# Rewritten routing of layer 1, spread over more of the attention over heads

## The chip, the cores and the metric

The kernel runs on one core of one Trainium2 chip. The metric is device time in microseconds of that core. TensorE (PE) does matmuls and transposes, VectorE (DVE) and ScalarE (ACT) work on what lies in PSUM and SBUF, GpSimd (POOL) here scales, and issues the indirect transfers that scatter and gather rows, and SyncE (SP) issues the ordinary transfers. TensorE's granted clock is given as a share of its full 2.4 GHz.

## The reference

A decoder of two layers on 16 tiles of 128 tokens with 256 channels, all float32. Layer 0: linear attention, cross attention, a mixture of 8 experts. Layer 1: causal attention, an attention over the 16 heads of each single token, and a mixture of 32 experts and 8 zero experts, of which each token takes 6. The change touches the last two:

```python
score = jnp.einsum('bsid,bsjd->bsij', Q, K) / np.sqrt(HEAD_DIM)   # heads i, j of one token
attn = jnp.einsum('bsij,bsjd->bsid', softmax(score), V).reshape(b, s, D_MODEL)
x = x + attn @ Wo + bo

x = layernorm(x)                                  # then the mixture, added to x again
scores = softmax(x @ classifier_weight.T)         # 40 experts
_, topk_idx = top_k(scores + e_score_correction_bias, 6)
topk_w = take_along_axis(scores, topk_idx) * 2.5
out = x * (sum of the weights of experts 32 to 39)
for e in range(32):
    gate, up = split(x @ gate_up[e].T)
    out += routed_w[e] * (silu(gate) * up @ down[e].T)
```

## The kernel before

The 16 tiles form four token groups of four tiles (`TG` = 4). `decoder` runs its parts as blocks with a barrier between them. Those in question are `head_attention`, `dispatch` and `silu_blocks`.

**head_attention** (lines 774 to 1301) runs 16 steps n = 4 g + s, a quarter of a group each. The order of the work on each engine is written out by hand. In a step TensorE computes scores of the next step but needs all exponentials of the step before, ScalarE takes the exponentials (L1139) with the negated row maxima that VectorE finds (`largest`, L990), VectorE inverts the sums (`inverse`, L994), POOL scales by them in two halves (`scale`, L949, two instructions each), TensorE turns the result and weighs the values. One PSUM bank, `mx`, is shared by all other products; the list `USES` says in which order: turned values `vt`, the projections `k`, `q`, `v` and `o` in two halves each, the turned input `t`, and of the routing `r` (normed rows turned), `l` (logits) and `c` (counts).

Routing of one group of tokens runs through helpers: the norm (`norm_stats` L64 to L68 and `norm_apply` L74 on VectorE, `norm_pool` L85 to L87 on POOL), turning and logits on TensorE, then on VectorE `route_picks` (softmax, the six largest, a mask `sel`, weights; L1920), `route_ranks` (L1940, from counts that TensorE sums, L2026 and L2028), `route_places` (L1948: a place in the list of blocks of 128 rows for each token and pick; the prefix sum over 32 experts is five doublings, a copy and an addition each, L1960 and L1961), `route_settle` (L1981: running sums and who owns a block) and `route_shares` (L2000: the weight of each pick, and the zero experts' share added to the rows). `link` makes each of these operations wait for the one before it. POOL then sends the rows: `route_send` issues one indirect transfer of 128 rows for each tile and pick (L2038), 24 in a group.

Before the change the norm of group 0 stands in steps 6 and 7, of group 1 in steps 10 and 11 (`norm_apply` between the copies, `norm_stats` behind the places); turning behind steps 7 and 11, logits behind 8 and 12, picks behind 9 and 13, counts in the middle of 10 and 14, places at the end of 10 and 14, settling behind 11 and 15, shares behind 12 and 15. The first maximum of the next step stands behind all this in VectorE's queue. POOL sends 5, 6, 6 and 7 transfers of group 0 behind the scales of steps 11 to 14, and 8 of group 1 behind the last.

**dispatch** (L2042 to L2167) sends the other 16 of group 1, routes group 2 in one round of 24 transfers and group 3 in two rounds of 12 (`ROUNDS`), and meanwhile loads the weights of 32 experts (SP, three staging buffers), splits each into a bfloat16 high part (ScalarE, L2142) and low part (VectorE, L2104).

**silu_blocks** (L2170 on) computes 64 pairs of blocks. POOL gathers the results back, 6 transfers for each of 16 tiles (L2241), once the pairs that the tile's round can reach have been stored; the buffers of four tiles are reused, so tile T waits for the sums of tile T - 4. VectorE adds them (`combined`, L2265) beside the pairs, three a pair, from the pair on that a rule by round and tile allows.

Of the kernel before, what the change touches and what calls it, by code (L numbers as in the profile page):

```python
# [5 lines left out]
P = 128  # L6
NT = 16
# [766 lines left out]
def head_attention(nc, K, xs, W, ctx_dram, R, M):  # L774
# [9 lines left out]
    with ExitStack() as ctx:  # L784
# [29 lines left out]
        RB = [norm_buffers(sb, f"route{b}") for b in range(IN_HEADS)]  # L814
        RB[IN_HEADS - 1]["xn"] = M["xn1"]
        L = route_scratch(lambda n, s, d=F32: sb("route_" + n, s, d))
        index_i = sb("index_i", [P, NR1], mybir.dt.int32)
        block_i = sb("block_i", [P, 1], mybir.dt.int32)
        steps_i = sb("steps_i", [P, NT], mybir.dt.int32)
# [8 lines left out]

        USES = [("t", 1, 0), ("t", 1, 1)]
        for n in range(NN):  # L830
# [4 lines left out]
            if s == 2 and g >= 2:  # L835
                USES.append(("c", g - 2, 0))
# [6 lines left out]
            if s == 3 and 1 <= g <= IN_HEADS:  # L843
                USES += [("r", g - 1, 0), ("r", g - 1, 1)]
            if s == 0 and g >= 2:
                USES.append(("l", g - 2, 0))
# [20 lines left out]

        def halves(ap):
            return ap.rearrange("p (a c n) -> p a c n", a=2, c=KC)

        def routed_half(half):
            return L["rxT"][:, :, half * 2 * P:(half + 1) * 2 * P].rearrange("p c (a n) -> p a c n", a=2)

# [6 lines left out]
        def sequences(buf):  # L880
            return buf[:].rearrange("p h (t s) -> p s (h t)", s=NS)

        SHARES = {12: 0, 15: 1}
        SENDS = {11: (0, range(0, 5)), 12: (0, range(5, 11)), 13: (0, range(11, 17)), 14: (0, range(17, TG * TOP1)),
                 15: (1, range(SENT_IN_HEADS))}
# [3 lines left out]
        def _(sp):  # L889
# [55 lines left out]
        def _(pool):  # L945
# [13 lines left out]
            pool.iota(index_i[:], pattern=[[1, NR1]], base=0, channel_multiplier=0).then_inc(MS["iotas"], 1)  # L959
            pool.iota(block_i[:], pattern=[[0, 1]], base=0, channel_multiplier=1).then_inc(MS["iotas"], 1)  # L960
            pool.iota(steps_i[:], pattern=[[P, NT]], base=0, channel_multiplier=0).then_inc(MS["iotas"], 1)
# [7 lines left out]
            for n in range(NN):  # L969
                g, s = n // U, n % U  # L970
                if s == 3 and 1 <= g <= IN_HEADS:
                    norm_pool(pool, MS, RB[g - 1], K, g - 1)
                if s == 3 and g + 2 < NG:
                    bias_pool(pool, S, xs, W["bo"], g + 2)
                if n + 1 < NN:
                    scale(n + 1, 0)
                if s == 1 and g + 2 < NG:
                    norm_pool(pool, S, B, K, g + 2)
                if n + 1 < NN:
                    scale(n + 1, 1)  # L980
                if n in SENDS:
                    k, picks = SENDS[n]
                    pool.wait_ge(MS["placed"], k + 1)
                    route_send(pool, M, k, RB[k]["xn"], picks)

        @block.vector
        def _(dve):
# [20 lines left out]
            def taken(use):  # L1008
# [7 lines left out]
                elif use[0] == "l":  # L1016
                    link(dve, M, dve.tensor_reduce(L["nm"][:], mlg, AX.X, ALU.max, negate=True))
                    op = dve.tensor_tensor(L["sh"][:], mlg, L["nm"][:].unsqueeze(2).to_broadcast([P, TG, NE1]), ALU.add)
# [11 lines left out]
            dve.wait_ge(MS["iotas"], 3)  # L1030
            dve.tensor_copy(M["index"][:], index_i[:])
            dve.tensor_copy(M["blocks"][:], block_i[:])
            dve.tensor_copy(M["steps"][:], steps_i[:])
            for n in ("cnt", "nb", "last", "sofar", "own"):
# [28 lines left out]
            for n in range(NN):  # L1063
# [11 lines left out]
                if s == 3 and 1 <= g <= IN_HEADS:  # L1075
                    norm_apply(dve, MS, RB[g - 1], xs, g - 1)
                if s == 2 and g >= 2:
                    taken(("c", g - 2, 0))
# [4 lines left out]
                if follows:  # L1083
                    inverse(n + 1, 0)
                if s < 3 and g + 1 < NG:
# [11 lines left out]
                if s == 3 and 1 <= g <= IN_HEADS:  # L1097
                    taken(("r", g - 1, 1))
                if s == 0 and g >= 2:
                    taken(("l", g - 2, 0))  # L1100
                if s == 1 and g >= 2:
                    route_picks(dve, M, L, R, g - 2)
                if s == 2 and g >= 2:
                    wait_emptied(dve, ("c", g - 2, 0))
                    route_places(dve, M, L, g - 2)
                if s == 2 and 1 <= g <= IN_HEADS:
                    wait_emptied(dve, ("o", g - 1, 1))
                    norm_stats(dve, MS, RB[g - 1], xs, g - 1)
                if s == 3 and g >= 2:
                    route_settle(dve, M, L, g - 2)  # L1110
                if n in SHARES:
                    route_shares(dve, M, L, xs, RB[SHARES[n]]["xn"], SHARES[n])
# [4 lines left out]
        def _(act):  # L1117
# [8 lines left out]
            def taken(use):  # L1126
# [5 lines left out]
                op.then_inc(S["mx_act"], 1)  # L1132

# [19 lines left out]
            for n in range(NN):  # L1153
# [4 lines left out]
                if s == 1 and g >= 2:  # L1158
                    wait_emptied(act, ("l", g - 2, 0))
                    act.activation(L["ex"][:], L["sh"][:], ACT.Exp).then_inc(MS["exped"], 1)  # L1160
# [16 lines left out]
                if s == 3 and 1 <= g <= IN_HEADS:  # L1177
                    taken(("r", g - 1, 0))

        @block.tensor  # L1180
        def _(pe):
# [13 lines left out]
            def chunk(use):  # L1195
# [8 lines left out]
                if what == "c":  # L1204
                    pe.wait_ge(MS["chosen"], g + 1)
# [1388 lines left out]
```

## Time and profile before

| | us |
|---|---|
| median of 3 runs | 1539.01 (1538.97 to 1539.16) |
| the profiled execution | 1532.38 |
| its span | 1530.5 |
| busy: PE, DVE, ACT, POOL | 1075.3, 852.2, 665.5, 701.1 |

The profile shows one execution; its times are from the span's start. Busy shares of engines are means over stages with different limits, so the views below are cut into stages and steps. A releaser in brackets is what ended the idle time of the engine ahead of an instruction.

### The profile page before, as it was taken

The numbers are of one execution on the slowest core, as the hardware profiler recorded it, in microseconds if no ns is written. First come the engines' busy times: TensorE is split into PE (matmuls) and PEld (weight loads), VectorE is DVE, ScalarE is ACT, GpSimd is POOL, SyncE is SP. The second block draws the span as 40 slices with busy tenths as digits, with TensorE's granted clock in tenths as the row PEclk, the third lists the DMA queues.
The fourth block names the chain that finished last, engine by engine and source line by source line (L and its number), as shares of the span: only waits on it lengthen the run. The fifth ranks groups of instructions, "written<-read, shape, count | busy, mean of one in ns | idle before, by whom it ended". The sixth has DMA issues, their size and how long they took to land. (4 is left out here: it accounts for less than half of the span.)

```text
span 1530.5 us, 28809 instructions
## 1 busy us (share of the span) xinstructions
PE 1075.3 (70%) x8707; PEld 821.8 (54%) x8708; DVE 852.2 (56%) x2106; ACT 665.5 (43%) x2340; POOL 701.1 (46%) x837
## 2 busy tenths in 40 slices
PE   4786788875299999946888847887643013999870
PEld 1454566652288888844666525565532012887750
DVE  1543666645155555524888545666674673556663
ACT  1221677730144545523666606764430313555440
POOL 1776455524588100023766433452574734006675
PEclk9899999965599999976999977999675555999985
DMA  8224333201344111130000052654213735668764
GB/s 284 78 77 136 111 122 119 69 1 55 117 118 148 51 55 41 42 116 14 29 27 14 1 105 53 106 109 67 67 54 107 231 102 169 191 188 247 232 191 123
DMA packets 129949, 159.45 MB, mean 104 GB/s; under 512 B 13840, under 2 KB 106318, under 8 KB 129856
## 3 DMA queue, kind: packets, MB, share of 16 engines
q1 hardware_dynamic: 115008, 119.68, 27.6%
q0 software_dynamic: 14848, 38.59, 8.2%
q8 instruction: 51, 0.84, 0.2%
q14 instruction: 42, 0.34, 0.1%
HBM read 88.72 MB, written 72.88 MB: 106 GB/s over the span
## 5 line engine op out<-in xcount | busy, mean ns | idle before, releaser
L2241 POOL DMA_INDIRECT se_got<-back,m_place x96 | 97.5, 1016 | 133.1 <-DMA back<-se_yr 96.7
L1139 ACT ACTIVATE ha_p<-ha_sc,ha_nm 128x128 f32<-128x128 f32 x256 | 91.3, 396 | 89.8 <-DVE ha_nm L990 54.4
L949 POOL TENSOR_TENSOR ha_p<-ha_p,ha_rz 128x512 f32<-128x512 f32 x64 | 66.3, 1056 | 115.3 <-DVE ha_rz L994 115.3
L1751 DVE TENSOR_TENSOR gb_hb<-gb_ph,sp_b 128x512 f32<-128x512 f32 x92 | 63.6, 692 | 95.7 <-PE gb_ph L1835 93.6
L445 POOL DMA_INDIRECT sa_got<-back_rows,place x32 | 32.8, 1024 | 179.3 <-POOLq L32 170.5
L608 ACT ACTIVATE sa_p<-sa_sc,sa_nm 128x128 f32<-128x128 f32 x256 | 90.8, 389 | 34.4 <-DVE sa_nm L489 32.1
L608 ACT ACTIVATE xa_p<-xa_sc,xa_nm 128x128 f32<-128x128 f32 x256 | 90.8, 390 | 27.0 <-PE xa_tp L693 15.5
L1835 PE MATMUL gb_ph<-gb_xh,sp_wh 128*128 128x256 bf16 x368 | 101.5, 276 | 0.7 <-issue 0.7
L1835 PE MATMUL gb_ph<-gb_xl,sp_wh 128*128 128x256 bf16 x368 | 101.5, 276 | 0.0
L1835 PE MATMUL gb_ph<-gb_xh,sp_wl 128*128 128x256 bf16 x368 | 101.5, 276 | 0.0
L436 POOL TENSOR_TENSOR xa_p<-xa_p,xa_rz 128x512 f32<-128x512 f32 x64 | 65.0, 1042 | 66.6 <-DVE xa_rz L493 66.6
L1785 ACT ACTIVATE gb_hf<-gb_hb 128x512 f32<-128x512 f32 x92 | 57.8, 628 | 75.5 <-DVE gb_hb L1751 75.5
L436 POOL TENSOR_TENSOR sa_p<-sa_p,sa_rz 128x512 f32<-128x512 f32 x64 | 67.0, 1069 | 50.7 <-DVE sa_rz L493 50.5
L2307 ACT ACTIVATE se_yr<-se_py 128x512 f32<-128x512 f32 x64 | 38.2, 597 | 89.5 <-PE se_py L2366 89.5
L2347 PE MATMUL se_pg<-m_wh,se_xh 128*128 x256 | 72.2, 282 | 1.5 <-DVE se_xl L2249 0.7
L2347 PE MATMUL se_pg<-m_wl,se_xh 128*128 x256 | 71.7, 280 | 0.0
L2347 PE MATMUL se_pg<-m_wh,se_xl 128*128 x256 | 71.4, 279 | 0.0
L1849 PE MATMUL gb_py<-sp_wh,gb_hh 128*128 x368 | 70.2, 273 | 0.3 <-DVE gb_hl L1755 0.3
L1849 PE MATMUL gb_py<-sp_wl,gb_hh 128*128 x368 | 70.2, 273 | 0.0
L1849 PE MATMUL gb_py<-sp_wh,gb_hl 128*128 x368 | 70.2, 273 | 0.0
L2038 POOL DMA_INDIRECT sent<-rt_n_xn,m_place x48 | 53.0, 1105 | 33.2 <-DVE m_place L1978 18.9
L1755 DVE TENSOR_TENSOR gb_hl<-gb_hf,gb_hh 128x512 bf16<-128x512 f32 x92 | 65.3, 709 | 0.6 <-ACT gb_hh L1787 0.6
(479 smaller groups left out, 3350.0 us busy)
## 6 DMA issues: line engine op xcount, KB each, us to landing
sent<-sp_zero SPq DMA_DIRECT2D x8, 2048.0 KB, 7.9
se_xr<-sent SPq DMA_DIRECT2D x64, 256.0 KB, 3.1
back<-se_yr SPq DMA_DIRECT2D x64, 256.0 KB, 4.3
rt_stage<-in_L_ffn_w SPq DMA_DIRECT2D x32, 384.0 KB, 4.1
sp_stage<-in_L_ffn_w SPq DMA_DIRECT2D x32, 256.0 KB, 2.7
sp_stage<-in_L_ffn_w POOLq DMA_DIRECT2D x32, 256.0 KB
sent_rows<-sp_zero SPq DMA_DIRECT2D x1, 5888.0 KB, 19.2
gb_xr<-sent_rows SPq DMA_DIRECT2D x23, 256.0 KB, 2.8
```

What stands on the lines that cost most here:

```text
L436: pool.tensor_tensor(p[:, b], p[:, b], rz[:, b, :].unsqueeze(2).to_broadcast([P, 4, P]), ALU.mult).then_inc(S["scaled"], 1)
L608: op = act.activation(p[:, b, j, :], sc[b][:, j, :], ACT.Exp, bias=nm[:, b, j:j + 1], accum_out=z[:, b, j:j + 1])
L949: pool.tensor_tensor(p[:, b], p[:, b], rz[:, b, :].unsqueeze(2).to_broadcast([P, 4, P]), ALU.mult).then_inc(S["scaled"], 1)
L1139: op = act.activation(p[:, b, j, :], sc[b][:, j, :], ACT.Exp, bias=nm[:, b, j:j + 1], accum_out=z[:, b, j:j + 1])
L1751: dve.tensor_tensor(hb[:, u % 2], ph[u % 4][:], b1, ALU.add).then_inc(S["biased"], 1)
L1755: dve.tensor_tensor(hl[:, u % 4], hf[:, u % 2], hh[:, u % 4], ALU.subtract).then_inc(S["lo"], 1)
L1785: act.activation(hf[:, u % 2], hb[:, u % 2], ACT.Gelu_apprx_tanh)
L1835: op = pe.matmul(ph[u % 4][:, j, :], W[w][:, bass.ds(e * 2, 1), at:at + P].rearrange("p a n -> p (a n)"), x[:, m % 4, kc, :], start=(n == ...
L1849: op = pe.matmul(py[m % 2][:, a * C:(a + 1) * C], h[:, u % 4, j, a * P:(a + 1) * P], W[w][:, bass.ds(e * 2 + 1, 1), at:at + C].rearrange(" ...
L2038: pool.indirect_dma_start(out=M["sent"], out_offset=at, in_=xn[:, t, :], in_offset=None, bounds_check=NB1 * P - 1, oob_is_err=False).then_ ...
L2241: pool.indirect_dma_start(out=got[:, t, c, :], out_offset=None, in_=M["back"][0:2 * done[k] * P, :], in_offset=bass.IndirectOffsetOnAxis(a ...
L2347: op = pe.matmul(pg[m % 2][:, a, :], x[:, m % 2, kc, a, :], part(w, es[2 * m + a], kc * C), start=(n == 0), stop=(n == 3 * KC - 1))
```

## The change

- The routing of groups 0, 1 and 2 is taken up in the attention (before: 0 and 1), in smaller parts: `route_picks` becomes `route_shift`, `route_softmax`, `route_choose` and `route_weights`, `route_places` becomes `route_ends`, `route_keys` and `route_places`. VectorE runs one part of a step between the inverses of the two halves (`beside_exponentials`) and one at the step's end (`behind_step`); turning stands behind steps 7 and 12, logits behind 8 and 13, counts behind 10 and 15. Group 2 is normed behind step 15, and turned, with logits, softmax, choosing and weights, behind the loop, ahead of the last output projection.
- POOL sends five transfers of group 0 behind each of steps 12, 13 and 14, the other 9 and six of group 1 behind the last scale, in all 30. `dispatch` sends 66: 18 of group 1 and four rounds of 12, since group 2 too is split.
- The arithmetic of places: a count rounded up to blocks by adding and subtracting a large number instead of a comparison with 16 steps and a sum, the prefix sum by one `tensor_tensor_scan`, and the owners of blocks once at the end instead of in each round. The weights of picks (`route_shares`) for all groups, and the zero experts' shares (`route_zero`) for groups 1 to 3, are computed at the end of `dispatch`.
- Weights: five staging buffers instead of three, and SP issues the first five loads in `head_attention`, behind the third group's y. The low parts on VectorE stand in groups of 4, 2, 2, 4, 4, 4, 3, 3, 3 and 3 between the parts of the routing.
- `silu_blocks`: six rounds, so six limits of the gathers (pairs 28, 40, 46, 52, 58, 64; before 28, 40, 52, 58, 64), and the pairs from which VectorE adds a tile are worked out by a recurrence: 34, 37, 39, 42, 46, 49, 51, 54, 57, 59, 62, 64 for the first twelve tiles (before 32, 35, 38, 41, 44, 47, 50, 53, 56, 59, 62, 65).

```diff
-IN_HEADS, SENT_IN_HEADS = 2, 8
-ROUNDS = [(0, 0, 4), (1, 0, 4), (2, 0, 4), (3, 0, 2), (3, 2, 4)]
+NSTAGE = 5
+SENT_IN_HEADS = 6
+ROUNDS = [(0, 0, 4), (1, 0, 4), (2, 0, 2), (2, 2, 4), (3, 0, 2), (3, 2, 4)]
 # head_attention
+        TURNS, LOGITS, COUNTS = {7: 0, 12: 1}, {8: 0, 13: 1}, {10: 0, 15: 1}
 # SP
+                if g == NG - 1:
+                    for e in range(NSTAGE):
+                        sp.dma_start(M["stage"][:, e, :], w_dram[e]).then_inc(M["w_in"][e], 16)
 # POOL
-                if n in SENDS:
-                    k, picks = SENDS[n]
-                    pool.wait_ge(MS["placed"], k + 1)
-                    route_send(pool, M, k, RB[k]["xn"], picks)
+                if 12 <= n < 15:
+                    pool.wait_ge(MS["placed"], 1)
+                    route_send(pool, M, 0, RB[0]["xn"], range(5 * (n - 12), 5 * (n - 11)))
+            norm_pool(pool, MS, RB[2], K, 2)
+            route_send(pool, M, 0, RB[0]["xn"], picks_of(0)[15:])
+            pool.wait_ge(MS["placed"], 2)
+            route_send(pool, M, 1, RB[1]["xn"], picks_of(1)[:SENT_IN_HEADS])
+            pool.wait_ge(M["scattered"][0], 16 * len(picks_of(0)))
 # DVE
+            def beside_exponentials(n):
+                if n == 6:
+                    norm_stats(dve, MS, RB[0], xs, 0)
+                if n == 9:
+                    route_softmax(dve, M, L, R, 0)
+                if n == 10:
+                    route_choose(dve, M, L)
+                if n == 11:
+                    route_ends(dve, M, L, 0)
+                if n == 12:
+                    route_places(dve, M, L, 0)
+                    norm_apply(dve, MS, RB[1], xs, 1)
+                if n == 13:
+                    route_zero(dve, M, L, R, xs, RB[0]["xn"], 0)
+                if n == 14:
+                    route_softmax(dve, M, L, R, 1)
+                if n == 15:
+                    norm_stats(dve, MS, RB[2], xs, 2)
+            def behind_step(n):
+                if n == 6:
+                    norm_apply(dve, MS, RB[0], xs, 0)
...
+                if n == 10:
+                    route_weights(dve, M, L, 0)
+                    norm_stats(dve, MS, RB[1], xs, 1)
+                if n == 11:
+                    route_keys(dve, M, L, 0)
+                if n == 14:
+                    route_choose(dve, M, L)
+                    route_weights(dve, M, L, 1)
...
+            norm_apply(dve, MS, RB[2], xs, 2)
+            route_round(dve, M, L, 1)
+            taken(("r", 2, 1))
+            taken(("l", 2, 0))
+            route_softmax(dve, M, L, R, 2)
+            route_choose(dve, M, L)
+            route_weights(dve, M, L, 2)
             for half in range(2):
                 taken(("o", NG - 1, half))
+def route_ends(dve, M, L, k):
+    old, now = k % 2, 1 - k % 2
+    cnt, end = M["cnt"][:, now], M["ends"][:, k + 1]
+    link(dve, M, dve.tensor_scalar(L["round"][:], cnt, P / 2 - 0.5, P * 2.0 ** 23, ALU.add, ALU.add))
+    link(dve, M, dve.tensor_scalar(M["cap"][:, now], L["round"][:], P * 2.0 ** 23, None, ALU.subtract))
+    link(dve, M, dve.tensor_tensor(L["new"][:], M["cap"][:, now], M["cap"][:, old], ALU.subtract))
+    link(dve, M, dve.tensor_tensor_scan(end, M["ones"][:], L["new"][:], M["ends"][:, k, NR1 - 1:NR1], ALU.mult, ALU.add))
...
 # dispatch, DVE
+            norm_stats(dve, MS, B, xs, g)
+            for k in FIRST:
+                dve.wait_ge(S["counted"], k - FIRST[0] + 1)
+                link(dve, M, route_ranks(dve, M, L, k, rank, tot[:]))
+                route_round(dve, M, L, k)
+                if k == FIRST[0]:
+                    norm_apply(dve, MS, B, xs, g)
+            low_weights(range(0, 4))
+            dve.wait_ge(S["logits"], 1)
+            route_shift(dve, M, L, lg[:]).then_inc(S["shifted"], 1)
+            route_softmax(dve, M, L, R, g)
+            route_choose(dve, M, L)
+            route_weights(dve, M, L, g)
+            for j, k in enumerate(LAST):
+                dve.wait_ge(S["counted"], k - FIRST[0] + 1)
+                link(dve, M, route_ranks(dve, M, L, k, rank, tot[:]))
+                route_round(dve, M, L, k)
+                low_weights(range(4 + 2 * j, 6 + 2 * j))
+            route_owners(dve, M, before, *owner_scratch)
+            for h in range(1, NG):
+                route_zero(dve, M, L, R, xs, M["xn"][h] if h < g else B["xn"], h)
+                low_weights(range(4 + 4 * h, 8 + 4 * h))
+            for h in range(NG):
+                route_shares(dve, M, h, eq, eq2, sums)
+                low_weights(range(20 + 3 * h, 23 + 3 * h))
 # silu_blocks
+    GATHER, LAG = 2.6, 3
+    back_at, free = [], 0
+    for k in round_of:
+        free = max(free, done[k] + LAG) + GATHER
+        back_at.append(math.ceil(free))
-                ready = sum(m >= done[k] + 4 + 3 * (T - round_of.index(k)) for T, k in enumerate(round_of)) * TOP1
+                ready = sum(m >= b for b in back_at) * TOP1
```

## Rows read from the trace of the kernel before

**Rows 1.** Three stages: us, busy PE, PEld, DVE, ACT, POOL, PEclk, DMA share, GB/s

```profile
882.80:1164.30 281.50, 185.57 (x1612) 132.39 (x1612) 163.69 (x438) 127.73 (x565) 123.14 (x133) 0.81 0.41 81
...
1164.30:1284.60 120.30, 12.50 (x73) 10.97 (x73) 77.87 (x253) 29.36 (x38) 71.14 (x68) 0.51 0.50 165
...
1284.60:1530.50 245.90, 185.65 (x1536) 149.52 (x1536) 135.68 (x288) 107.10 (x257) 102.71 (x97) 0.87 0.64 191
```

**Rows 2.** The same view by steps 6, 7 and 10 to 13 of the attention over heads

```profile
996.01:1006.11 10.10, 9.46 (x94) 6.31 (x93) 7.01 (x14) 6.82 (x35) 4.82 (x5) 1.00 0.43 55
...
1006.11:1020.97 14.86, 9.64 (x101) 7.49 (x101) 10.27 (x28) 9.39 (x37) 10.21 (x12) 0.89 0.57 110
...
1047.07:1063.38 16.31, 12.38 (x107) 8.24 (x107) 10.29 (x36) 6.97 (x34) 2.59 (x3) 0.79 0.32 36
...
1063.38:1084.54 21.16, 9.56 (x96) 7.69 (x92) 14.92 (x54) 8.98 (x36) 8.97 (x9) 0.68 0.32 55
...
1084.54:1097.78 13.24, 9.78 (x102) 8.68 (x101) 7.72 (x23) 7.21 (x34) 8.63 (x9) 0.76 0.50 124
...
1097.78:1116.67 18.89, 13.48 (x101) 10.87 (x100) 11.14 (x22) 7.54 (x35) 10.78 (x11) 0.72 0.11 39
```

**Rows 3.** ScalarE's waits from 996 to 1143 us: total us, times, longest

```profile
ACT ha_p L1139 <- DVE ha_nm L990: 36.1, 8, 8.7
```

**Rows 4.** Timeline inside steps 11 and 12: start, us, engine, line, operation [idle before]

```profile
1072.55 0.66 DVE L990 TENSOR_REDUCE ha_nm<-ha_sc 128x4 f32<-128x512 f32 x1
...
1080.41 0.41 ACT L1139 ACTIVATE ha_p<-ha_sc,ha_nm 128x128 f32<-128x128 f32 x1
...
1084.54 0.82 PE L1247 MATMUL ha_sc<-ha_kd,ha_qd 32*128 32x128 f32 x8
...
1094.49 3.35 PE L2017 MATMUL ha_mx<-_L_ffn_classifier_weight,ha_route_rxT 128*128 128x40 f32 x16
```

**Rows 5.** Timeline of POOL behind the last step: last scale, last transfer

```profile
1129.03 2.58 POOL L949 TENSOR_TENSOR ha_p<-ha_p,ha_rz 128x512 f32<-128x512 f32 x2 [0.31 <-DVE ha_rz L994]
...
1149.96 0.97 POOL L2038 DMA_INDIRECT sent<-m_xn,m_place  x1 [0.31 <-issue]
```

**Rows 6.** POOL's drain at the end of the block: ns min/median/max, start

```profile
L784 POOLq DRAIN  x1: 13189/13189/13189, 1141.0 to 1141.0; - x1
```

**Rows 7.** Groups of instructions in dispatch: busy us, mean ns | idle before, releasers

```profile
L2038 POOL DMA_INDIRECT sent<-rt_n_xn,m_place x48 | 53.0, 1105 | 33.2 <-DVE m_place L1978 18.9 <-issue 14.2
...
L2104 DVE TENSOR_TENSOR m_wl<-rt_stage,m_wh 128x768 bf16<-128x768 f32 x32 | 30.1, 957 | 24.3 <-ACT m_wh L2142 24.2
...
L2038 POOL DMA_INDIRECT sent<-m_xn,m_place x16 | 15.6, 975 | 4.8 <-issue 4.8
...
L87 POOL TENSOR_TENSOR rt_n_rs<-rt_n_ve,half 128x4 f32<-128x4 f32 x2 | 2.1, 1040 | 0.2
```

**Rows 8.** Timeline of VectorE in dispatch: ranks, prefix sum, next round's ranks

```profile
1235.51 0.18 DVE L1943 TENSOR_SCALAR rt_cap<-m_nb 128x32 f32<-128x32 f32 x1
...
1237.76 0.15 DVE L1960 COPY rt_e<-rt_new 128x1 f32<-128x1 f32 x1
...
1239.21 0.24 DVE L1964 TENSOR_SCALAR rt_end<-rt_e,m_sofar 128x32 f32<-128x32 f32 x1
...
1243.93 0.18 DVE L1943 TENSOR_SCALAR rt_cap<-m_nb 128x32 f32<-128x32 f32 x1
```

**Rows 9.** Timeline at the start of the expert blocks, POOL's first instruction

```profile
1284.61 5.22 POOL L2231 MEMSET se_got<- 128x6144 f32 x1 [9.16 <-POOLq L32]
```

**Rows 10.** Timeline of the expert blocks: a combining, then three gathers

```profile
1390.86 1.53 DVE L2265 SCALAR_TENSOR_TENSOR xs<-se_got,m_pw,xs 128x256 f32<-128x256 f32 x3 [2.46 <-DMA se_got<-back,m_place]
...
1417.46 0.99 POOL L2241 DMA_INDIRECT se_got<-back,m_place  x1 [6.31 <-DMA back<-se_yr]
...
1457.08 0.99 POOL L2241 DMA_INDIRECT se_got<-back,m_place  x1 [8.38 <-DVE xs L2265]
...
1519.43 0.99 POOL L2241 DMA_INDIRECT se_got<-back,m_place  x1 [0.30 <-issue]
```

More of the change, by code:

```diff
@@ L2055, in pb @@
             return ctx.enter_context(nc.psum_tensor("rt_" + n, s, d))
-        Bs = [norm_buffers(sb, f"n{b}") for b in range(2)]
+        B = norm_buffers(sb, "n")
         L = route_scratch(sb)
-        stage = sb("stage", [P, 3, 3 * C])
+        eq, eq2 = (sb(n, [P, TG, TOP1, NR1]) for n in ("eq", "eq2"))
+        sums = sb("sums", [P, TG, TOP1])
+        first = sb("first", [1, NB1 // 2])
+        before = sb("before", [P, len(ROUNDS), NR1])
+        owner_scratch = [sb(n, [P, 1]) for n in ("count", "whole", "rounds")]
@@ L2099, in _ @@
+            for k in range(len(ROUNDS)):
+                pool.wait_ge(M["scattered"][k], 16 * len(picks_of(k)))
         @block.vector
@@ new lines, in _ @@
+            for k in FIRST:
+                dve.wait_ge(S["counted"], k - FIRST[0] + 1)
[8 more added lines that the diff above has]
+            route_choose(dve, M, L)
@@ new lines, in _ @@
+            high_weights(range(0, 2))
+            for half in range(2):
+                act.wait_ge(S["full"], half + 1)
+                act.activation(L["rxT"][:, :, half * 2 * P:(half + 1) * 2 * P].rearrange("p c (a n) -> p a c n", a=2),
+                               mx[half][:].rearrange("p (a c n) -> p a c n", a=2, c=KC), ACT.Copy).then_inc(S["emptied"], 1)
+            high_weights(range(2, 4))
+            act.wait_ge(S["shifted"], 1)
+            act.activation(L["ex"][:], L["sh"][:], ACT.Exp).then_inc(MS["exped"], 1)
@@ new lines, in _ @@
+            route_counts(pe, K, M, FIRST[0], rank, tot[:]).then_inc(S["counted"], 1)
+            for half in range(2):
+                pe.wait_ge(MS["normed"], g * TG + 2 * half + 2)
+                for a in range(2):
+                    for c in range(KC):
+                        op = pe.transpose(mx[half][:, (a * KC + c) * P:(a * KC + c + 1) * P],
+                                          B["xn"][:, 2 * half + a, c * P:(c + 1) * P], K["ident"][:])
+                op.then_inc(S["full"], 1)
@@ new lines, in _ @@
+            pe.wait_ge(MS["placed"], FIRST[1])
+            route_counts(pe, K, M, FIRST[1], rank, tot[:]).then_inc(S["counted"], 1)
+            for half in range(2):
+                pe.wait_ge(S["emptied"], half + 1)
+                op = route_logits(pe, L, R, lg, (2 * half, 2 * half + 1))
+            op.then_inc(S["logits"], 1)
+            pe.wait_ge(MS["chosen"], g + 1)
+            for k in LAST:
+                pe.wait_ge(MS["placed"], k)
+                route_counts(pe, K, M, k, rank, tot[:]).then_inc(S["counted"], 1)
```

384 lines of the change are left out of this document (158 added, 226 removed).

## The prediction

> **What bounds the kernel now.** I first cut the span into stages, because the change touches three of them [rows 1]: the attention over heads (281.5 us), the routing stage behind it that I call dispatch (120.3 us) and the expert blocks with the gathers (245.9 us). The reader is to see that no engine is busy throughout any of them: in dispatch VectorE is busy for 77.9 us and POOL for 71.1 of 120.3, so waits decide.
>
> Then the attention by steps, cut where a score matmul starts [rows 2]. A step without routing (step 6, from 996.01) takes 10.1 us at a granted clock of 1.00. Where routing stands in the step, it takes 14.9, 16.3, 21.2, 13.2 and 18.9 us (steps 7, 10, 11, 12, 13), and the clock falls to between 0.68 and 0.89. The waits name the cause: ScalarE's exponentials wait eight times, 36.1 us in all, for VectorE's row maximum, 8.7 us at worst [rows 3]. In the timeline [rows 4] that maximum of step 11 starts at 1072.55, 9.2 us into the step, right behind the places and the statistics of group 1. So VectorE's order of work, more than its amount (8 to 15 us busy), stretches the steps.
>
> At the end of this stage POOL's queue and the y path run side by side: POOL's last scale ends at 1131.61 and its last transfer starts at 1149.96 [rows 5]; its drain then holds until 1141.0 + 13.19 = 1154.2, 3.3 us behind the end of that transfer [rows 6].
>
> In dispatch POOL's transfers are the longest queue [rows 7]: 16 of group 1 take (15.6 + 4.8) / 16 = 1.27 us each; 48 later ones, with VectorE's splitting of weights beside them, (53.0 + 14.2) / 48 = 1.40; and POOL waits 18.9 us once, for the places of the last group. One round on VectorE, ranks to settling, is 1243.93 - 1235.51 = 8.4 us [rows 8]. The next stage starts 9.15 us behind the last transfer's end [rows 9]. In the expert blocks the gathers on POOL end last: two waits of 6.3 and 8.4 us lie in their queue, and the last one starts at 1519.43 [rows 10].
>
> The profiled execution took 1532.38 us, 6.63 below the median of 1539.01. I make the sum against 1532.38 and put 6.63 on top.
>
> **The change, part by part.**
>
> *Attention, steps 7 to 13.* Routing leaves the places ahead of a maximum. Step 7: normalizing group 0 goes behind step 6, while its statistics fill VectorE's wait for the exponentials. Of the 4.8 us above a plain step about 3.5 remain, because group 0's turning still stands there: in step 11 the last exponential ends at 1080.82, and the next score starts at 1084.54 [rows 4], where it could have started at about 1081. Gain 1.4 (0 to 2). Step 10: the choosing that held the first maximum now stands behind the second half's inverses, and the counts leave the middle for the end: 16.3 to 10.4, gain 5.9. Step 11: places, counts and the turning are gone, the keys (four operations) are at its end: 21.2 to 10.6, gain 10.6. Step 12: the turning (3.7) stands where the logits (3.35 at the low clock [rows 4]) stood: loss 0.4. Step 13: logits and output projection stay, the weighting of group 0's rows leaves and only its shared experts' part (four operations) comes: gain 0.4, between 0 and 5 as the clock falls out. Cover: the added operations, 1.7 to 3.6 us in a step, fit in the 3.1 us that VectorE is idle in a plain step (7.0 of 10.1 busy [rows 2]), where it waits for exponentials; without that cover I would lose about 1 us in each of steps 10 to 14, 5 in all.
>
> The prefix sum by one scan instruction is not in the trace. Below: 0.19 us, as a 128x32 operation takes; above: the ten doubling operations that it replaces, 1239.21 - 1237.76 = 1.45 us [rows 8]. I take 0.4, nearer to the small ones, since it too runs over 32 elements; between the ends lie 1.3 us a round, and they count only where a round sets the end.
>
> *POOL in the attention.* Five transfers behind steps 12, 13 and 14 are 6.4 us beside two scales (2.6 with the gap between them [rows 5]), 9.0 in a step of 10 or more: no queue builds up, but with five instead of seven a scale moves by up to 2.5 us, of which I count 1.2 behind step 14. Behind the last scale stand 5 transfers, POOL's part of the norm (1.3, from the 1.04 of its larger operation [rows 7]), then 9 and 6 transfers: 20 x 1.27 + 1.3 = 26.7. The tail behind them lies between the 3.3 of [rows 6] and the 9.15 of [rows 9]; I take 4.1, since 30 transfers drain here where 32 did. That is 30.8 where 32.7 went by from 1131.61 to 1164.30. The y path (copies, store, load, output projection) ended last in those 32.7; without the picks and places of group 1 ahead of its copies I estimate 28 for it, and if it keeps its time, only the 1.2 are left. Gain 1.2 + 1.9 = 3.1, between 0 and 5. SP issues five loads of expert weights in this stage, behind the third group's y; they wait for nothing, and only the fourth group's y, some 30 us later, is queued behind them: 0. Sum of the attention: 1.4 + 5.9 + 10.6 - 0.4 + 0.4 + 3.1 = **21.0**.
>
> *Dispatch.* POOL: 3.4 us to its first transfer as before (statistics and norm of a group), 66 transfers instead of 64, no norm between them. VectorE now has the places of group 2's halves first and those of group 3 next: round 2 ends some 8 us in, round 3 at 16, and four weights, softmax, choosing and round 4 (4.2 us each with 16 small linked operations) at about 35, where POOL comes to round 4 at 3.4 + 42 x 1.40 = 62. The 18.9 us wait goes, with 27 us to spare. Pitch: 32 low parts and 12 wide operations of the shares lie beside 66 transfers, two for three; that is the share of [rows 7], with 32 low parts on 48 transfers, so I take its 1.40. The ends are 1.27, no lengthening, and 1.91, each wide operation of 0.957 us holding a transfer in full. 66 x 1.40 = 92.4, plus 3.4, plus 9.15 and 0.15 for two more transfers in the drain: 105.1, gain **15.2**; by 1.27 it is 23.8, by 1.91 a loss of 18.5. VectorE must stay below that: it loses a norm, a picking and half of each round (8.4 to 4.2), and gains a fourth round, one weighting of shared experts and two shares, about 71 us of work for 77.9.
>
> At one point a rule speaks against this. The trace shows (1.40 - 1.27) x 48 / 32 = 0.19 us of lengthening for each low part, if all lie beside transfers. The Trainium skill, page "SBUF — State Buffer", section "SBUF: two separate sides", says that VectorE and GpSimd share a port pair under an exclusive lock, which a VectorE operation with two SBUF inputs holds for the whole instruction against a GpSimd operation that reads SBUF. By that the pitch would be the 1.91; the trace has a fifth of the lengthening.
>
> *Expert blocks.* The blocks stay, the gathers run by six limits instead of five. First gather unchanged. The combining of tile 0 starts at pair 34, not 32, so VectorE no longer stands still for 2.5 us at 1390.86 [rows 10]; pairs before the second batch come about 2.8 us earlier, and its wait shrinks from 6.3 to 3.5. The third batch needs only pair 46 instead of 52, so its 8.4 us go. 71 gathers from then on at 1.32: gain 2.8 + 8.4 = **11.2**; taken between 7 and 15.
>
> Sum: 21.0 + 15.2 + 11.2 = 47.4. 1532.38 - 47.4 = 1485.0; with 6.63 it is 1491.6, say **1491**.
>
> **The rivals.**
>
> *Weights become the bound of dispatch.* VectorE waits 24.2 us for high parts [rows 7]. For: the low parts are bunched behind the rounds, and loads share the DMA engines with the transfers. Against: five buffers instead of three, five loads in advance. If VectorE's 71 us keep 24.2 of waits and some 15 for products of TensorE, it ends at 110, the stage at 112: 7 more, 1498.
>
> *TensorE's clock stays low in the attention.* For: it was 0.68 to 0.79 in steps 10 to 13 [rows 2]. Against: a plain step has 1.00, and it fell where TensorE waited most. If half of the 21 us is lost so, 1502.
>
> *The full lock.* For: the lengthening exists. Against: it is 0.19 us of 0.957. The pitch of 1.91 gives 66 x 0.51 = 34 more, 1525.
>
> *Slower: the low clock throughout.* Place: steps 6 to 13, with routing and transfers now spread into all of them. At 1.2 GHz a plain step, whose TensorE is busy for 9.46 us, takes up to 18.9; eight of them are 151 us, where [rows 2] has 121 from 996.01 to 1116.67. That is 30 lost against 26 won in the other stages: +4, 1543. It decides from a mean step of 18.4 us on. Against: now two of the eight are above that, both with routing ahead of the maximum or stacked behind it.
>
> *The change doesn't do what it says.* The places of round 4 would have to come 27 us late for POOL to wait as before; then dispatch and expert blocks keep their time and only the attention gains: 1518. If that is eaten by VectorE's added work, no change.
>
> **How the numbers follow.** Forecast 0.58 (1480 to 1500), weights 0.13, half of the attention's gain 0.14, the full lock 0.03, late places 0.04 (half of it no change), slower 0.04, and 0.04 for a gain above 59 us, as by the pitch of 1.27. The range takes the forecast, the first two rivals with some slack above, and half of what the lower bound of the pitch gives with that of the gathers below: 1474 to 1510. A measurement of this kernel can tell about 0.2%, 3 us, from no change. Faster 0.94, same 0.02, slower 0.04.
>
> **What would show it.** Right: steps 10 and 11 near 10.5 us and no maximum later than 3 us into its step; POOL's transfers without a wait for places in dispatch, which takes 105 us; no wait above 4 us inside the gathers, the last one some 224 us into the last stage (1519.43 - 1284.60 = 234.8 before). Wrong: VectorE's or the weights' end deciding the barrier of dispatch, a pitch above 1.5 us, or steps above 13 us at a clock below 0.8 where no turning or logits stand.

## The result and the profile after

The changed kernel takes 1491.26 us (median of 4 runs, 1489.31 to 1493.49) against 1539.09 on the same chip: ratio 0.9689 [0.9672, 0.9706], 47.8 us less. Forecast were 1491 us, in a range of 1474 to 1510. The profiled execution took 1491.76 us, its span is 1489.4.

The three stages of the changed kernel, columns as in [rows 1]:

```profile
882.00:1147.20 265.20, 189.84 (x1636) 136.32 (x1637) 165.30 (x411) 128.51 (x568) 121.05 (x131) 0.81 0.46 93
1147.20:1252.05 104.85, 6.83 (x45) 6.04 (x45) 70.00 (x185) 27.83 (x35) 75.27 (x68) 0.50 0.52 173
1252.05:1489.40 237.35, 181.94 (x1536) 148.86 (x1536) 135.65 (x288) 106.82 (x257) 105.11 (x97) 0.88 0.66 198
```

The attention is 16.3 us shorter than in the trace of before, dispatch 15.5, the expert blocks 8.6; 0.8 come from ahead of them, where nothing was changed. Busy times move little (VectorE in the attention 163.7 before, 165.3 now; in dispatch 77.9 and 70.0): most of what went is waiting.

The attention by steps, for [rows 2], with step 9 added (step 7, 9, 10, 11, 12, 13):

```profile
1007.23:1020.69 13.46, 8.33 (x100) 6.53 (x100) 9.73 (x19) 9.12 (x37) 9.34 (x11) 1.00 0.65 119
...
1033.36:1049.71 16.35, 14.67 (x109) 10.65 (x108) 9.72 (x19) 8.13 (x36) 4.55 (x5) 0.90 0.39 63
1049.71:1060.36 10.65, 9.89 (x107) 6.74 (x106) 8.74 (x27) 7.36 (x35) 2.50 (x4) 1.00 0.49 63
1060.36:1071.98 11.62, 7.43 (x87) 6.26 (x85) 11.12 (x30) 6.75 (x34) 4.55 (x6) 0.75 0.59 92
1071.98:1085.91 13.93, 8.92 (x96) 6.97 (x92) 11.45 (x26) 9.01 (x36) 6.61 (x7) 0.75 0.66 175
1085.91:1104.12 18.21, 14.07 (x117) 11.86 (x116) 10.82 (x21) 7.35 (x34) 11.38 (x12) 0.78 0.20 73
```

Steps 10 and 11 lose 5.7 and 9.5 us. Step 9 is not in [rows 2]: it took 14.28 us before and takes 16.35 now. In this stretch ScalarE's waits for VectorE's maximum fell from 36.1 us [rows 3] to 11.2; those for TensorE's turning, which came second before, are now the longer ones (the first line is from before, the other two from the changed kernel, 996 to 1125 us):

```profile
ACT ha_p L1139 <- PE ha_tp L1256: 19.6, 6, 5.1
```

```profile
ACT ha_p L1174 <- PE ha_tp L1292: 32.5, 7, 8.6
ACT ha_p L1174 <- DVE ha_nm L996: 11.2, 4, 4.0
```

Dispatch by groups, as in [rows 7]; no wait for places is left ahead of a transfer, and VectorE's wait for high parts fell from 24.2 to 0.3 us:

```profile
L2098 POOL DMA_INDIRECT sent<-m_xn,m_place x42 | 47.6, 1133 | 12.7 <-issue 12.7
L2160 DVE TENSOR_TENSOR m_wl<-m_stage,m_wh 128x768 bf16<-128x768 f32 x32 | 28.9, 954 | 0.8 <-ACT m_wh L2198 0.3
...
L2098 POOL DMA_INDIRECT sent<-rt_n_xn,m_place x24 | 26.4, 1101 | 7.3 <-issue 7.3
```

In the expert blocks, for [rows 9, 10]: POOL's first instruction, the gather that waits for tile 4's limit, and the last one:

```profile
1252.06 5.22 POOL L2302 MEMSET se_got<- 128x6144 f32 x1 [7.58 <-POOLq L33]
...
1382.60 1.00 POOL L2312 DMA_INDIRECT se_got<-back,m_place  x1 [2.77 <-DMA back<-se_yr]
...
1478.33 1.00 POOL L2312 DMA_INDIRECT se_got<-back,m_place  x1 [0.30 <-issue]
```

The wait ahead of tile 4 is 2.8 instead of 6.3 us, the one ahead of tile 8 is gone, the last gather starts 226.3 us into the stage instead of 234.8.

### The profile page after: what moved, and what is told of

The parts are those of the page before. It is cut to its first block and busy times, and to the rows that moved or that the text cites. A ratio compares the mean times of both kernels' runs of the same rounds, so it can differ in the third digit from the quotient of the medians.

```text
span 1489.4 us, 28721 instructions
## 1 busy us (share of the span) xinstructions
PE 1068.3 (72%) x8703; PEld 818.1 (55%) x8704; DVE 859.6 (58%) x2011; ACT 665.2 (45%) x2339; POOL 706.2 (47%) x835
## 5 line engine op out<-in xcount | busy, mean ns | idle before, releaser
L2408 PE MATMUL se_px<-ident,se_xr 128*128 128x128 f32 x256 | 39.2, 278 | 72.4 <-DMA se_xr<-sent 72.4
L1794 DVE TENSOR_TENSOR gb_hl<-gb_hf,gb_hh 128x512 bf16<-128x512 f32 x92 | 77.9, 847 | 0.6 <-ACT gb_hh L1826 0.6
L2408 PEld LDWEIGHTS se_px<-ident,se_xr 128*128 128x128 f32 x256 | 30.8, 144 | 72.7 <-DMA se_xr<-sent 72.7
```

The source lines that it names most:

```text
L1794: dve.tensor_tensor(hl[:, u % 4], hf[:, u % 2], hh[:, u % 4], ALU.subtract).then_inc(S["lo"], 1)
L2408: op = pe.transpose(px[m % 2][:, c, a, :], xr[:, m % NX, a, c * P:(c + 1) * P], K["ident"][:])
```

## The experiments

Times of a run are compared through the ratio to the kernel before on the same chip; executions of one kernel spread by some 5 us either way in these sessions, so effects of 1 to 3 us are read from stages of the traces.

**The kernel before, profiled again.**

> The kernel before, profiled once more, because its profiled execution (1532.38 us) lies 6.6 us below its median and the two traces together account for 40.6 us of the 47.8 that the medians show. Theory A (the first profiled execution was a quick one): the profile now comes near 1539 us, and some stages are longer than in the first trace, by 6.6 us in all; I look for them in the attention over heads, where TensorE's granted clock moves (1006 to 1164 us). Theory B (profiling itself makes this kernel quicker): the profiled execution stays near 1532 while the timed ones stay at 1539.

Ratio 0.9995 [0.9976, 1.0014], median 1536.68 us of 10 runs (1532.86 to 1544.14); the profiled one took 1532.86. Its stages:

```profile
879.65:1164.48 284.83, 188.13 (x1612) 133.62 (x1612) 163.77 (x438) 127.68 (x565) 123.26 (x133) 0.80 0.39 80
1164.48:1284.09 119.61, 12.50 (x73) 10.98 (x73) 77.95 (x253) 29.36 (x38) 70.47 (x69) 0.51 0.51 166
1284.09:1530.80 246.71, 185.30 (x1536) 150.03 (x1536) 135.47 (x288) 107.10 (x257) 103.34 (x97) 0.87 0.64 190
```

Again the profiled execution is at the low end of the timed ones, so theory A fell; B fits this kernel but not the changed one, whose profiled execution lies 0.5 us above its median. Chance is not excluded: the timed executions of this kernel spread from 1531.7 to 1544.1 us over the sessions. The attention differs by 3.4 us between two profiles of the same kernel, so no smaller difference between two traces can be trusted for this stage as a whole. Its steps 6 to 12 repeat within 0.1 us; step 13 (20.41 us for 18.89) and the end behind it (49.24 for 47.63) make most of the difference.

**The third limit of the gathers put back.**

```diff
+    done[2] = done[3]
     GATHER, LAG = 2.6, 3
```

> The changed kernel with the third limit of the gathers put back: tiles 8 to 11 all wait for pair 52, as before the change, and the combining follows. Theory A (the gathers on POOL end last, and the split limit removed a wait): POOL's wait ahead of tile 8 comes back, 5 to 8 us, and the time rises by 5 to 8 us over the changed kernel's 1491.3, to 1496 to 1499. Theory B (the expert blocks end by the pairs and the combining, the wait is covered): the time stays within 1.5 us of 1491.3.

Ratio 0.9710 [0.9683, 0.9738]; the expert blocks take 239.99 us, 2.65 more, and the wait ahead of tile 8 (the second line) is back with 2.5 us only:

```profile
1384.14 1.00 POOL L2313 DMA_INDIRECT se_got<-back,m_place  x1 [3.62 <-DMA back<-se_yr]
...
1418.70 0.99 POOL L2313 DMA_INDIRECT se_got<-back,m_place  x1 [2.48 <-DMA back<-se_yr]
```

The direction is theory A's, the size a third of it: most of the 8.4 us wait went by something else.

**The old rule for the additions.**

```diff
-                ready = sum(m >= b for b in back_at) * TOP1
+                ready = sum(m >= done[k] + 4 + 3 * (T - round_of.index(k)) for T, k in enumerate(round_of)) * TOP1
```

> The changed kernel with the old rule for the pair from which VectorE adds a tile (the first tile of a round four pairs behind its limit, then one tile every three pairs), the six limits kept. Theory A (the additions came too early and VectorE stood still for them, which held up the pairs and so the limits of the next gathers): waits of 2 to 8 us for gathered rows come back between the pairs, POOL's wait ahead of tile 4 is 6 us again instead of 2.8, the expert blocks grow by 3 to 6 us from 237.3. Theory B (the gathers run on POOL alone and the place of the additions is covered): the expert blocks stay within 1 us.

Ratio 0.9721 [0.9683, 0.9758]; expert blocks 241.68 us, 4.3 more. POOL's wait ahead of tile 4, then VectorE's waits for gathered rows from 1340 us to the store of the last pair (total, times, longest), here and in the changed kernel:

```profile
1386.36 1.00 POOL L2312 DMA_INDIRECT se_got<-back,m_place  x1 [7.39 <-DMA back<-se_yr]
```

```profile
DVE xs L2336 <- DMA se_got<-back,m_place: 18.8, 6, 4.0
```

```profile
DVE xs L2336 <- DMA se_got<-back,m_place: 1.5, 2, 1.0
```

That is what the other part was: additions placed too early held VectorE, VectorE held the pairs, and the pairs held POOL's limits. The two parts of the edit, 2.65 and 4.3 us, make 7.0 of the 8.6. The two put back together were not run, and in the versions that leave this stage alone it takes 236.2 to 238.0 us, so each part is known to about 1 us.

**Three staging buffers.**

```diff
-NSTAGE = 5
+NSTAGE = 3
```

> The changed kernel with three staging buffers for the expert weights and three loads issued in the attention, instead of five and five. Theory A (POOL's 66 transfers set the length of dispatch, VectorE is done 21 us before the last one): VectorE waits more for high parts, but dispatch stays at 105 us within 1 us and the time within 2 us of 1491.3. Theory B (five buffers keep VectorE from becoming the bound): dispatch grows by 7 us or more, to 1498 or above.

Ratio 0.9692 [0.9669, 0.9716], dispatch 105.17 us. VectorE waits 11.3 us for high parts instead of 0.3, but its last work ends at 1229.3 and POOL's last transfer starts at 1237.8. Theory A: the loads are covered, also by three buffers.

**Without the low parts.** This version leaves out the low parts of the weights: VectorE writes zeros in their place.

```diff
-dve.tensor_tensor(M["wl"][:, e, :], stage[:, e % NSTAGE, :], M["wh"][:, e, :], ALU.subtract)
+dve.memset(M["wl"][:, e, :], 0.0)
```

> The changed kernel without the low parts of the expert weights: VectorE writes zeros where it would subtract, so the products with the low parts add nothing. The loads and the high parts stay. Theory A (a transfer that starts while a VectorE operation with two SBUF inputs runs waits for its end): the 66 transfers go from a pitch of 1.43 to about 1.31, dispatch from 104.8 to 97 us, the time falls by 7 to 8 us. Theory B (the transfers are slower because the weight loads share the DMA engines with them): the pitch stays above 1.40 and dispatch within 2 us.

Ratio 0.9632 [0.9592, 0.9672]; dispatch 98.69 us, 6.2 less, at a pitch of 1.334 us. By groups:

```profile
L2098 POOL DMA_INDIRECT sent<-m_xn,m_place x42 | 44.2, 1052 | 12.7 <-issue 12.7
...
L2098 POOL DMA_INDIRECT sent<-rt_n_xn,m_place x24 | 23.6, 985 | 7.3 <-issue 7.3
L2160 DVE MEMSET m_wl<- 128x384 uint32 x32 | 12.1, 378 | 9.0 <-ACT m_wh L2198 7.1
```

The loads are the same, so theory B fell: 6.2 / 32 = 0.19 us for each low part, the number that the prediction had taken from before. (The pitch stays above theory A's 1.31; the wide operations of the shares still lie beside the transfers.)

**More transfers in the steps.**

```diff
-                if 12 <= n < 15:
+                if n in SENDS:    # {12: range(0, 7), 13: range(7, 15), 14: range(15, 20)}
-            route_send(pool, M, 0, RB[0]["xn"], picks_of(0)[15:])
+            route_send(pool, M, 0, RB[0]["xn"], picks_of(0)[20:])
-SENT_IN_HEADS = 6
+SENT_IN_HEADS = 11
```

> The changed kernel with 7, 8 and 5 transfers of group 0 behind steps 12, 13 and 14 instead of 5, 5 and 5, and with the five places that this frees behind the last scale used for group 1: 11 instead of 6 of its transfers in the attention, so dispatch issues 61 instead of 66. Theory A (POOL stands idle for 3.4 and 4.2 us behind the five transfers of steps 12 and 13, and dispatch is as long as its transfers): the attention keeps its length within 1.5 us, dispatch falls by 5 x 1.43 = 7.1 us to 97.7, the time by 6 to 8 us to about 1484. Theory B (the transfers hold up the scales, or VectorE ends dispatch): the attention grows by 3 us or more, or dispatch falls by less than 4, and the time stays above 1487.

Ratio 0.9658 [0.9619, 0.9697], median 1484.90 us. Dispatch falls to 98.38 (6.5 us for the 7.1 forecast), the attention is 265.99 (0.8 more). POOL's scales behind the longer runs of transfers hardly waited:

```profile
1093.07 2.25 POOL L952 TENSOR_TENSOR ha_p<-ha_p,ha_rz 128x512 f32<-128x512 f32 x2 [0.99 <-DVE ha_rz L1001]
...
1109.11 2.11 POOL L952 TENSOR_TENSOR ha_p<-ha_p,ha_rz 128x512 f32<-128x512 f32 x2 [0.26 <-DVE ha_rz L1001]
```

VectorE still comes last ahead of each (idle 0.99 and 0.26 us), so the steps keep 13.93 and 18.21 us: theory A.

**The softmax at the end of step 9.**

```diff
# beside_exponentials
-                if n == 9:
-                    route_softmax(dve, M, L, R, 0)
# behind_step
+                if n == 9:
+                    route_softmax(dve, M, L, R, 0)
```

> The changed kernel with the softmax of group 0 (four operations) moved from the wait inside step 9 to its end. Same work. Theory A (in step 9 it stands ahead of VectorE's half of the q projection, on which the shared bank and so TensorE's output projection wait, and two of its operations are stretched from 0.33 to 0.87 and 1.05 us beside POOL's scaling): step 9 falls from 16.35 to 14.3 us, step 10 stays within 0.7 us of 10.65, those two operations take 0.33 us again, the attention is 1.5 to 2 us shorter. Theory B (the 2 us are TensorE's clock, 0.90 in that step against 1.00 before): step 9 stays above 15.5 us.

Ratio 0.9682 [0.9639, 0.9726]. The changed kernel first, with the scale beside, then this run (VectorE and POOL in step 9):

```profile
1044.59 2.12 POOL L951 TENSOR_TENSOR ha_p<-ha_p,ha_rz 128x512 f32<-128x512 f32 x2 [10.65 <-DVE ha_rz L1000]
...
1044.94 0.87 DVE L1975 TENSOR_TENSOR ha_route_pr<-ha_route_ex,ha_route_rz 128x160 f32<-128x160 f32 x1
...
1045.84 1.05 DVE L1976 TENSOR_TENSOR ha_route_cand<-ha_route_pr,w_L_ffn_corr 128x160 f32<-128x160 f32 x1
```

```profile
1046.11 0.32 DVE L1975 TENSOR_TENSOR ha_route_pr<-ha_route_ex,ha_route_rz 128x160 f32<-128x160 f32 x1
1046.46 0.33 DVE L1976 TENSOR_TENSOR ha_route_cand<-ha_route_pr,w_L_ffn_corr 128x160 f32<-128x160 f32 x1
```

The two operations are short again and step 10 stays at 10.70, but step 9 is 15.32, not 14.3. Both theories hold a part of it. The run with more transfers, whose edit begins in step 12, has the softmax inside step 9 but the full clock; this run has the softmax outside but a lower clock (step 9 of either, columns as in [rows 1]):

```profile
1032.08:1047.05 14.97, 13.28 (x110) 9.20 (x109) 9.65 (x19) 8.12 (x36) 4.54 (x5) 1.00 0.41 69
```

```profile
1029.45:1044.77 15.32, 14.28 (x109) 10.41 (x109) 7.53 (x15) 8.14 (x36) 4.10 (x5) 0.89 0.42 73
```

With neither, before the change, step 9 took 14.28 us; with both it takes 16.35 in the changed kernel, and 16.10 or more in the other runs that leave it alone and have the low clock there. So the softmax costs 0.7 to 1.0 us and the clock 1.0 to 1.4. The softmax does it in the way that theory A names: in the changed kernel VectorE's half of the q projection follows it, and TensorE's output projection waits for that:

```profile
1046.92 0.75 DVE L1008 TENSOR_SCALAR ha_st_q<-ha_mx,ha_bq 128x512 f32<-128x512 f32 x1
...
1047.82 1.96 PE L1267 MATMUL ha_mx<-w_L_xattn_Wo,ha_yT 128*128 128x256 f32 x8 [0.65 <-DVE ha_st_q L1008]
```

The low clock does not always fall into step 9, so steps 7 to 9 together tell more: 40.9 and 41.0 us before, 41.4 to 42.5 in the changed kernel and its versions that leave these steps alone, 40.6 here. What decides in which of the three steps the clock falls stays open. The attention takes 261.9 us here, and 262.3 to 265.5 in the changed kernel and the versions that leave it alone.

**All picks back at the end of step 9.**

```diff
# behind_step, from beside_exponentials (softmax n == 9, choose n == 10) and n == 10 (weights)
+                if n == 9:
+                    route_softmax(dve, M, L, R, 0)
+                    route_choose(dve, M, L)
+                    route_weights(dve, M, L, 0)
```

> The changed kernel with all picks of group 0 (softmax, choosing, weights) put back in one piece to the end of step 9, ahead of the first maximum of the next step, where the kernel before had them. The amount of VectorE's work is the same. Theory A (it was the place ahead of the maximum that stretched step 10): step 10 grows from 10.65 us to 13 or more, step 9 shrinks by 1 to 1.5 us from 16.35, the time rises by 2 to 5 us, to 1493 to 1496. Theory B (step 10 was long because of the counts in its middle and the slower clock, not the picks): step 10 stays below 11.5 us, the time falls by about 1 us.

Ratio 0.9704 [0.9681, 0.9727]. Step 9 14.28, step 10 11.91: neither theory's number. The picks ahead of the maximum cost 1.3 us of the 5.7 that step 10 had gained. Step 9 gives back more than that: steps 7 to 11 take 63.5 us here, and 63.5 to 64.8 in the changed kernel and the versions that leave them alone. So cutting the picks of group 0 into parts, as the change does it, gained no time; with the softmax alone moved to the end of step 9 these steps take 62.9.

**The counts back in the middle of step 10 as well.**

```diff
+            if n == 10:                      # USES, ahead of the v projection
+                USES.append(("c", 0, 0))
# and in the same place: chunk on TensorE, taken on VectorE behind copied(n, 1)
```

> The picks of group 0 at the end of step 9, as in the earlier run (step 10: 11.91 us there), and the counts of group 0 also back in the middle of step 10, ahead of the v projection in the shared bank. Theory A (the counts in the middle made step 10 long: TensorE's v projection waits for the choice and for VectorE's reading of the counts, and then runs at the low clock): step 10 grows to 14.5 us or more. Theory B (step 10 of the kernel before was long by the picks ahead of the first maximum): step 10 stays below 12.5 us.

This run and the next have one execution each (1492.54 and 1494.38 us), so only their steps are compared. Step 10 of the run before this one and of this one (windows as above):

```profile
1044.21:1056.12 11.91, 9.92 (x107) 6.72 (x106) 9.68 (x32) 7.07 (x35) 2.60 (x3) 1.00 0.45 50
```

```profile
1047.43:1063.79 16.36, 12.60 (x108) 8.25 (x107) 10.28 (x36) 6.98 (x34) 2.60 (x3) 0.79 0.30 36
```

TensorE in step 10: the first of the counts and the v projection in this run, then the v projection in the run before this one and in the changed kernel:

```profile
1052.97 0.18 PE L2092 MATMUL ha_mx<-m_sel,earlier 128*128 128x32 bf16 x1 [1.92 <-DVE ha_vt L1019]
...
1055.32 3.78 PE L1226 MATMUL ha_mx<-ha_cT,w_L_xattn_Wkv 128*128 128x512 f32 x4 [1.84 <-DVE ha_route_r L2017]
```

```profile
1049.67 1.98 PE L1221 MATMUL ha_mx<-ha_cT,w_L_xattn_Wkv 128*128 128x512 f32 x4 [1.83 <-DVE ha_vt L1017]
```

```profile
1053.25 1.98 PE L1222 MATMUL ha_mx<-ha_cT,w_L_xattn_Wkv 128*128 128x512 f32 x4
```

16.36 us, the 16.31 of before [rows 2]: theory A. The counts wait 1.9 us for VectorE's copy of the turned values out of the shared bank, which stands behind the picks and a maximum in VectorE's queue; the v projection waits 1.8 us more, for VectorE's reading of the counts. Behind the two waits it runs at the low level of the clock, 3.78 us for 1.98. In the run before this one the v projection has the first wait alone and keeps the full clock. So the 5.7 us of step 10 are 1.3 by the picks and 4.4 by the counts on top of them; the counts in the middle without the picks ahead of the maximum were not run. Step 11 falls from 11.20 to 10.19 us, since the counts are no longer read ahead of its maximum: over both steps they cost 3.4.

**The places back at the end of step 10.**

```diff
+                if n == 10:
+                    route_round(dve, M, L, 0)     # ends, keys, places, ahead of norm_stats; gone from steps 11 and 12
```

> The run with the counts in the middle of step 10 and, on top, ends, keys and places of group 0 in one piece at the end of step 10, ahead of the statistics of group 1 and of the first maximum of the next step, in the order of the kernel before but with the new arithmetic (about 5.5 us instead of 7.4). Theory A (the places ahead of the maximum stretched step 11): step 11 grows from 11.6 us to 15 or more; what is still missing to the 21.2 before is the turning (3.7, now in step 12) and the shorter arithmetic. Theory B (the amount of VectorE's work, or the clock, decides): step 11 stays below 13 us.

Step 11 in the run with the counts, and in this one:

```profile
1063.79:1073.98 10.19, 6.71 (x88) 5.53 (x85) 9.41 (x26) 7.25 (x34) 4.90 (x6) 0.88 0.61 105
```

```profile
1062.18:1077.31 15.13, 7.43 (x84) 6.26 (x85) 11.86 (x38) 7.29 (x34) 4.88 (x6) 0.73 0.43 70
```

Theory A. The run with the counts differs by this edit alone, so the place costs 4.9 us in step 11, part of it by the clock (0.73 for 0.88). Steps 12 and 13, from which the parts are gone, give back 2.0: steps 10 to 13 take 61.3 us for 58.7. The 6.0 us that are missing to the 21.16 of before are put down to the turning that left the step and to the shorter arithmetic; no run tells these two apart. The attention of this and the run with the counts is 268.7 and 269.0 us, against 281.5 before the change and 265.2 behind it. So what the three runs put back of group 0 makes 3.5 of the 16.3 us in all; the other large parts, those 6.0 in step 11 and 4.5 behind step 13, are read from the traces and shown by no run.

**Softmax and transfers together.**

> The softmax of group 0 at the end of step 9 and the 7, 8 and 5 transfers with 11 of group 1 in the attention, together. Theory A (they touch different engines and stages): the gains add, 1.0 us of the attention and 6.5 us of dispatch, the time is near 1483, below both kernels. Theory B (the earlier end of VectorE's steps is eaten by POOL, which ends the stage 2.4 us behind VectorE): only the 6.5 us of dispatch are left, 1484.5.

Both diffs from above. Ratio 0.9659 [0.9641, 0.9677], median 1484.85 us of 5 runs: no different from the transfers alone (0.9658), though its attention is 262.77 us. So theory B, or too small to be timed. Both versions are faster than the kernel before. Against the changed kernel the intervals of the ratios touch; there it is the dispatch of the traces, 98.4 for 104.85 us in both, that shows the gain.

## Why the prediction was right, and where not

**Right, by mechanism and size.** Dispatch: 105.1 forecast, 104.85 measured. POOL's transfers are its length: the wait for places is gone, with round 4 placed far ahead; the pitch is 1.428 for 1.40, and the tail 7.6 for 9.3 us, errors of 1.8 and 1.7 that cancel, which is luck. In the tail POOL's drain grew as forecast, from 5.28 to 5.45 us, but the wait for the last transfer to land fell from 2.9 to 1.2. The first rival (weights) fell: VectorE's last work ends at 1223.6, POOL's last transfer at 1244.5. Steps 10 and 11 came out at 10.65 and 11.62 for 10.4 and 10.6, steps 12 and 13 at 13.93 and 18.21 for 13.6 and 18.5. From the score in step 13's end to dispatch, 43.1 us for 44.5, with POOL last. Of the signs that were to show it, one was missed: the first maximum of step 11 comes 3.7 us into it (9.2 before) and that of step 7 3.9, not within 3. Five of the six scans took 0.28 us (0.4 assumed); the one in step 11, beside a scaling of POOL, took 1.00. One of the five:

```profile
1126.60 0.28 DVE L2021 TENSOR_TENSOR_SCAN m_ends<-m_ones,m_ends,ha_route_new 128x32 f32<-128x32 f32 x1
```

**Right in the number, wrong in the cause.** For step 10's 5.9 us (5.7 measured) the prediction named "the choosing that held the first maximum" and only in passing the counts. The picks alone are 1.3 of them; moving the counts behind the v projection gives the rest, by a second wait of TensorE and the low clock after it. And the counts did not vanish from step 11's side: read at the end of step 10, they cost it 1.0 us, the 1.0 by which it missed its forecast.

**Mis-sized.** The third limit was to free 8.4 us and the additions 2.8; the runs show 2.65 and 4.3. [Rows 10] name VectorE's sum of tile 4 as what ended the wait ahead of tile 8, but in that trace the sum was done at 1433.1 us and the store of the 52nd pair landed at 1456.2, so it was the limit, as the prediction had it. That store came late because pair 46 (counted from 0) had been held up: its product starts 7.6 us behind that of pair 45, where 2.8 is usual, and in between VectorE waits for tile 4's rows (the kernel before):

```profile
1428.86 1.53 DVE L2265 SCALAR_TENSOR_TENSOR xs<-se_got,m_pw,xs 128x256 f32<-128x256 f32 x3 [4.73 <-DMA se_got<-back,m_place]
```

So two causes shared the 8.4 us. The waits on POOL fell about as forecast, from 6.3 to 2.8 and from 8.4 to nothing; the stage gained 8.6 for 11.2 because the gathers are 1.34 to 1.35 us apart instead of the 1.32 assumed, about 2.4 us over all of them. Why they are is not shown.

**Wrong.** The cover, VectorE's idle time in the wait for exponentials, held in steps 10 to 13, not in step 9, for which no term stood in the sum: there VectorE's half of the q projection is queued behind the softmax, and TensorE's output projection behind that. This makes up to 1.0 of the 2.1 us that step 9 lost, the lower clock the rest. Steps 7 to 9 lose 1.5 us (41.0 to 42.5, in other versions 0.4 or more) where 1.4 were to be won; step 7 alone did win its 1.4. The attention gained 16.3 us for the 21.0 forecast: besides these 2.9, steps 10 and 11 gave 15.2 for 16.5 and the end 4.5 for 3.1, and the stretch ahead of step 7 became 1.9 us longer (123.3 to 125.2 us), which lies within the spread of its versions (123.3 to 126.7).

**A sum that matched by an offset.** The parts were to give 47.4 us against the trace of before; the trace of after is only 40.6 us shorter. That the median fits is luck: it does because 6.63 us were put on top for the gap between that profile and its median, and the changed kernel's profile has no such gap. Two profiles of before lie 6.7 and 3.8 us under their medians, nine of the changed kernel and its versions 0.8 on average (from 4.2 under to 2.4 above). Where the timed executions of before spend the difference no trace shows: it stays open. The low clock throughout and the late places did not come about; the full lock did in part (below).

## What to carry to other kernels

When an operation is put into a wait of its engine, ask what that engine does next and who waits for it: the idle time of VectorE in step 9 was free, the product behind it was not. A small product in a shared bank ahead of a large one costs its wait and then the clock: put it last. Work that adds rows up beside a pipeline is to start when the rows have landed, not when they might have; and a wait seen in a trace may have two causes, of which removing one gives only a part.

## What the hardware showed that was not expected

A transfer on POOL is held up only if it starts while a VectorE operation with two SBUF inputs is running: so all 19 of the 66 did that took over 1.1 us in the changed kernel's dispatch. From it:

```profile
1203.06 0.97 POOL L2098 DMA_INDIRECT sent<-m_xn,m_place  x1 [0.30 <-issue]
1203.15 2.70 DVE L2160 TENSOR_TENSOR m_wl<-m_stage,m_wh 128x768 bf16<-128x768 f32 x3
...
1204.34 1.48 POOL L2098 DMA_INDIRECT sent<-m_xn,m_place  x1 [0.30 <-issue]
...
1224.37 0.97 POOL L2098 DMA_INDIRECT sent<-rt_n_xn,m_place  x1 [0.30 <-issue]
```

The first one starts 0.09 us ahead of the low parts and takes 0.97 us, as the ones do that have no VectorE work beside them; the next starts among them and takes 1.48. The low parts themselves take 0.95 us each either way. POOL's scaling, 1.05 us an instruction, does hold VectorE: 0.33 became 0.87 and 1.05 us in step 9. The Trainium skill, page "SBUF — State Buffer", section "SBUF: two separate sides", has such a lock for the whole instruction, held by whichever of the two engines starts first. The scaling agrees with it; the transfers agree only at their start, which is why 32 low parts cost 6.2 us and not the 34 of the rival.

POOL's drain at the end of dispatch grows with the transfers that stand ahead of it: 5.04 us behind 61 (the run with more transfers in the steps), 5.28 behind 64 (before) and 5.45 behind 66, about 0.08 us for each.
